# Setup of an AdaLN attention and expert block reordered: 29 warming matmuls, gate copies behind the gelus, FFN weights requested after the fourth projection, two rows of x to a partition

## The chip, the cores and the metric

The kernel runs on the 8 cores of one Trainium2 chip. Each core works on one of 8 batch elements, and the cores exchange nothing. A time is device microseconds of the slowest core.

## The reference

Each core computes, for its x of 512 tokens by 128 features and its conditioning vector c of 128:

```
mod = silu(c) @ wmod                       # six vectors of 128: sa, ca, ga, sb, cb, gb
ga, gb = sign(g) * max(|g|, 0.25)
h  = layernorm(x) * (1 + ca) + sa
q  = gelu(rope(h @ wqr + bqr))             # 16 heads of 8; the content parts of q and k have width 0
k  = gelu(rope(h @ wkr + bkr))
v  = gelu(h @ wkv + bkv) @ wv + bv         # through 32 latents
x  = x + ga * (causal_softmax(q k^T / sqrt(8)) v @ wo + bo)
h  = layernorm(x) * (1 + cb) + sb
scores = sigmoid(h @ gate_w^T)             # 16 experts, the top 8 by scores + expert_bias
x  = x + gb * (shared(h) + sum over the top 8 of combine * expert(h))
# expert and shared: (silu(h @ w_gate^T) * (h @ w_up^T)) @ w_down^T, all 128 wide
```

## The kernel before, in words

Every engine has one instruction stream, and the streams meet in semaphores. The head of each stream is written out by hand ("the setup"); behind it the streams follow an order that `work_orders()` (L1067 to L1216) works out in Python when the kernel is built.

**Setup.** SP issues all ten loads in a row (L245 to L254): x, the modulation block `mod_sb` (c and wmod), the projection block `proj_sb` (weights, biases and the identity), the rope tables, the mask, the gate weights wg, wv, the late block (wo, router), wu and wd. The last two and wg are 1088 KB each. x lies in four tiles; tile n holds tokens 128n to 128n+127, one row of 512 bytes a partition. DVE normalises x (L563 to L567: bn_stats, bn_aggr, three Newton steps on four values, and `normed`, L560, which scales four tiles), copies the modulation columns (L570, L571), and turns the transposed tiles into `hT` (L575) with scale and shift. Then it casts the identity twice (L577, L578), makes the signed gates (L581 to L588), and rotates (L593): four STTs, one for each projection, of which projections 0 and 1 (queries) are added by POOL (L290) and 2 and 3 (keys) by DVE (L606). ACT makes silu(c) (L370), copies the gates (L377, L378), then the gelus into `qk` and `qk_hi` (L382, L383) and the gelu of the latents (L388). DVE's `qk_lo` (L599) is the difference, so that two matmuls on rounded operands keep the precision. PE warms up with 13 matmuls (`keep_warm`, L782), makes four modulation columns (L789), transposes the normalised tiles (L795), makes the gates (L798), warms 3, runs the four projections and the latents (L803, L804) and warms 8. POOL clears `sel`, `vpad`, `mcol` and `ckv` (L272 to L275), waits for `proj_sb`, copies the identity into `sel` six times (L283), and clears quads 1 to 3 of `k_stack` (L286) with the rope add (L290) after the second of them.

**Attention.** The 16 heads form four quads. Queries and keys of a quad go through PE (L809, L810) into PSUM and are copied out by ACT (L392, L403, L410) and DVE (L618). `keys` of ACT and DVE need the clearing of their quad. The upper halves of the keys are laid out by four DMAs (L260), which queue behind the loads on SP. Each half of the tokens (h = 0, 1) and quad then has row tiles on PE (L843, L845) for DVE's maxima (L638); `split_max` (L651, L653) writes the maxima in two parts; `turn` (L853, L855) and ACT (L422) bring them into the queries; `col` tiles (L868) go through ACT's exp (L444), POOL's causal mask (L323) and PE's `attend` (L882).

**Experts.** Both halves run 17 experts (one shared): PE (L950 to L952), ACT's tanh (L468), DVE (L722, L731), PE's down (L967), ACT's weighing (L483), POOL's sum (L336). Gate and up weights are split in two parts first: ACT rounds them (`high_weights`, L435), POOL subtracts (`low_weights`, L310), six pieces each; POOL multiplies the down weights by the gate in three pieces (`gated_weights`, L316).

**The order.** `work_orders()` is a list scheduler. Each step has a cost in ns and the steps that it needs; a step's rank is the longest path behind it plus an amount from `FAVOUR` for its kind; among the steps that can start within 50 ns of the earliest, the highest rank goes first. Steps of one kind keep their order (`follows`). The stream of ACT has these lines for the wait that opens the copies of the gates and the one that opens the gelus:

```
act.wait_ge(pe_mods, 2)
act.activation(gates[:, :, :], b_gates, ACT.Copy).then_inc(act_gates, 1)
...
act.wait_ge((pool_rotated, dve_rotated)[t], 1)
act.activation(qk[:, t, :], rot[:, t, 0, :], ACT.Gelu).then_inc(act_gelu, 1)
```

## Time and profile before

| | us |
|---|---|
| three runs | 126.25, 126.69, 136.94 |
| median of the runs | 126.69 |
| profiled execution: span of its slowest core (core 3) | 125.1 |
| spans of its eight cores | 123.2 to 125.1 |
| PE, DVE, ACT, POOL busy in core 3 | 113.9, 91.8, 81.1, 69.5 |

The profiled execution's own device time is not recorded beside its span. Its span is 1.2 us under the fastest run and 1.6 us under the median. A span runs from the first to the last instruction of one core; a row of the timeline gives the start in us from the span's beginning, the duration in us, engine, line, operation and operands, and in brackets how long the engine had been idle and what released it. Durations of merged rows (x4) cover all of them. Ends of matmuls are modelled.

### The profile page before, as it was taken

The numbers are of one execution on the slowest core, as the hardware profiler recorded it, in microseconds if no ns is written. First come the engines' busy times: TensorE is split into PE (matmuls) and PEld (weight loads), VectorE is DVE, ScalarE is ACT, GpSimd is POOL, SyncE is SP. The second block draws the span as 40 slices with busy tenths as digits, with TensorE's granted clock in tenths as the row PEclk, the third lists the DMA queues.
The fourth block names the chain that finished last, engine by engine and source line by source line (L and its number), as shares of the span: only waits on it lengthen the run. The fifth ranks groups of instructions, "written<-read, shape, count | busy, mean of one in ns | idle before, by whom it ended". The sixth has DMA issues, their size and how long they took to land.

```text
span 125.1 us, 2563 instructions; the slowest of 8 cores (123.2 to 125.1 us)
## 1 busy us (share of the span) xinstructions
PE 113.9 (91%) x856; PEld 84.6 (68%) x856; DVE 91.8 (73%) x242; ACT 81.1 (65%) x199; POOL 69.5 (56%) x109
## 2 busy tenths in 40 slices
PE   5969985899859999999999999999999999999970
PEld 2256323463646666677656688899998989999960
DVE  5778985499999866757897785437876897777751
ACT  4052039999957145677664878748659977888860
POOL 8619379997897624305050230804677785556660
PEclk9986999999997799999999999999999999999998
DMA  2999992000340000000000000000000001000001
GB/s 84 161 299 308 317 337 123 0 5 3 74 96 0 0 3 5 0 0 0 0 5 0 0 5 0 3 0 5 0 0 0 3 5 42 0 0 0 5 0 42
DMA packets 2872, 6.03 MB, mean 48 GB/s; under 512 B 395, under 2 KB 2092, under 8 KB 2476
## 3 DMA queue, kind: packets, MB, share of 16 engines
q1 hardware_dynamic: 2860, 5.88, 16.2%
q8 instruction: 7, 0.11, 0.4%
q14 instruction: 5, 0.04, 0.1%
HBM read 5.09 MB, written 0.26 MB: 43 GB/s over the span
## 4 chain that ended last, share of the span: by engine, by line
PE 59%; DVE 13%; POOL 8%; issue 7%; DMA 5%; ACT 4%; SPq 1%; POOLq 1%; DVEq 0%
PE banks L868 10%; PE banks L967 9%; PE banks L882 9%; PE banks L843 8%; DMA proj_sb<-in_proj 5%; PE banks L950 5%; PE banks L952 5%; PE banks L951 5%; DVE mx L638 3%; POOL k_stack L286 3%; DVE k_stack L618 3%; PE banks L845 2%; DVE mcol L651 1%; PE banks L853 1%; ACT q_stack L392 1%
## 5 line engine op out<-in xcount | busy, mean ns | idle before, releaser
L336 POOL TENSOR_TENSOR xt<-xt,qk 128x256 f32<-128x256 f32 x33 | 24.2, 733 | 15.0 <-ACT qk L483 13.1
L638 DVE TENSOR_REDUCE mx<-banks 128x1 f32<-128x512 f32 (+3 forms) x44 | 26.6, 638 | 6.9 <-PE banks L845 6.6
L444 ACT ACTIVATE probs<-banks 128x384 f32<-128x384 f32 (+1 forms) x48 | 23.9, 526 | 11.3 <-PE banks L868 10.7
L323 POOL TENSOR_SCALAR_AFFINE_SELECT probs<-probs 128x256 f32<-128x256 f32 x32 | 12.8, 408 | 29.1 <-ACT probs L444 29.0
L967 PE MATMUL banks<-wd_raw,hid 128*128 128x128 f32 x136 | 20.7, 278 | 0.6 <-DVE hid L731 0.5
L483 ACT ACTIVATE qk<-banks,comb 128x128 f32<-128x128 f32 x62 | 19.3, 368 | 3.0 <-PE banks L967 1.3
L722 DVE SCALAR_TENSOR_TENSOR qk<-qk,banks 128x256 f32<-128x256 f32 x34 | 14.2, 417 | 8.0 <-ACT qk L468 8.0
L868 PE MATMUL banks<-qm_stack,k_stack 128*128 128x256 f32 x96 | 19.2, 301 | 0.2
L843 PE MATMUL banks<-k_stack,q_stack 128*128 128x512 f32 (+1 forms) x44 | 19.3, 468 | 0.0
L967 PEld LDWEIGHTS banks<-wd_raw,hid 128*128 128x128 f32 x136 | 17.8, 190 | 1.2 <-DVE hid L731 0.9
L731 DVE TENSOR_TENSOR hid<-qk,banks 128x256 f32<-128x256 f32 x34 | 14.2, 419 | 3.7 <-PE banks L967 1.3
L468 ACT ACTIVATE qk<-banks 128x256 f32<-128x256 f32 x34 | 13.1, 386 | 4.7 <-PE banks L952 2.6
L868 PEld LDWEIGHTS banks<-qm_stack,k_stack 128*128 128x128 f32 x96 | 14.3, 195 | 2.8 <-issue 1.2
L882 PE MATMUL banks<-probs,vpad 128*32 128x256 f32 (+1 forms) x192 | 12.6, 353 | 0.0
L782 PE MATMUL banks<-probs 128*128 128x512 bf16 x34 | 11.1, 465 | 1.3 <-DVE probs L518 1.3
L950 PE MATMUL banks<-qk_hi,wg_hi 128*128 128x256 f32 x34 | 12.1, 356 | 0.0
L845 PE MATMUL banks<-mask_sb,identb 128*128 128x128 bf16 (+2 forms) x44 | 11.5, 262 | 0.0
L843 PEld LDWEIGHTS banks<-k_stack,q_stack 128*128 128x128 f32 x44 | 8.9, 203 | 3.1 <-DVE mx L638 1.6
L952 PE MATMUL banks<-qk_hi,wu_hi 128*128 128x256 f32 x34 | 9.6, 281 | 0.0
L950 PE MATMUL banks<-qk_hi,wu_hi 128*128 128x256 f32 x34 | 9.5, 280 | 0.0
L951 PE MATMUL banks<-qk_hi,wu_lo 128*128 128x256 f32 x34 | 9.5, 280 | 0.0
L952 PE MATMUL banks<-qk_hi,wg_hi 128*128 128x256 f32 x34 | 9.5, 280 | 0.0
(126 smaller groups left out, 211.0 us busy)
## 6 DMA issues: line engine op xcount, KB each, us to landing
wg_raw<-in_wg SPq DMA_DIRECT2D x1, 1088.0 KB, 11.0
wu_raw<-in_wu SPq DMA_DIRECT2D x1, 1088.0 KB, 13.1
wd_raw<-in_wd SPq DMA_DIRECT2D x1, 1088.0 KB, 15.3
trig_sb<-in_trig SPq DMA_DIRECT2D x1, 512.0 KB, 8.4
k_stack<-trig_sb SPq DMA_DIRECT2D x4, 128.0 KB, 2.5
mod_sb<-in_mod SPq DMA_DIRECT2D x1, 384.5 KB, 5.3
proj_sb<-in_proj SPq DMA_DIRECT2D x1, 339.0 KB, 6.8
xt<-in_x SPq DMA_DIRECT2D x1, 256.0 KB, 3.1
```

What stands on the lines that cost most here:

```text
L336: pool.tensor_tensor(y, y, ye[:, n % 2, :], ALU.add).then_inc(pool_sum, 1)
L444: act.activation(dst, unit_tile(u)[:, 0:dst.shape[1]], ACT.Exp, scale=SCALE).then_inc(act_units, 1)
L483: ins = act.activation(ye[:, n % 2, cols], b_y(n)[:, cols], ACT.Copy, scale=comb[:, HN * h + t, e - 1:e])
L638: v.tensor_reduce(dst, tile_.rearrange("p (a c) -> p a c", a=dst.shape[1]), AX.X, ALU.max).then_inc(dve_rows, 1)
L722: v.scalar_tensor_tensor(out=th[:, n % 2, :], in0=th[:, n % 2, :], scalar=1.0, in1=b_gu(n)[:, 0:HT], op0=ALU.add, op1=ALU.mult).then_inc(d ...
L843: mm(dst, q_stack[:, g, m * P:cols], k_stack[:, g, heads[0]:heads[-1] + 1, 0:cols], start=True, stop=False, skip_group_check=True)
L868: last = mm(unit_tile(u)[:, HT * j:HT * (j + 1) - q0], k_stack[:, g, k % LANES, block * P:(block + 1) * P], qm_stack[:, quad(h, g) % 2, q0 ...
L882: last = mm(b_attn(h)[LANE * c:LANE * (c + 1), HT * gp + q0:HT * (gp + 1)], vpad[:, j, LANES * g + c, :], probs[h][:, g % 2, c, P_AT[h][j] ...
L950: mm(dst, hi[:, e, :], h2_hi[:, cols], start=(m == 0), stop=False, skip_group_check=True)
L951: mm(dst, lo[:, e, :], h2_hi[:, cols], start=False, stop=False, skip_group_check=True)
L952: last = mm(dst, hi[:, e, :], h2_lo[:, cols], start=False, stop=True, skip_group_check=True)
L967: last = mm(b_y(n)[:, P * t:P * (t + 1)], hid[:, n % 2, P * t:P * (t + 1)], wd_gb[:, n % NF, :], start=True, stop=True)
```

## The change

The loads are issued in another order and from two queues. x is laid out with two neighbouring rows to a partition in each half (1,024 bytes in one piece); `hT` is written back in token order, `back` reads every second column, and the stores follow the same layout. The modulation block comes in two loads: c with the first two modulations from ACT's queue, the other four behind the rope tables on SP. wg, wu and wd are issued only when four projections are done. POOL clears `sel` and quad 1 of `k_stack`, then copies the identity, clears `ckv` and `mcol`, adds the rope parts, and clears quads 2 and 3 last; ACT clears `vpad` ahead of silu(c). DVE copies two modulation columns ahead of `normed` instead of four behind it; the identity is cast by ACT behind `idle`; the signed gates stand behind DVE's low parts; ACT copies the gates and two modulation columns behind both gelus. The latents' gelu becomes a step of the planner. PE runs 13, 8, 4 and 4 warming matmuls, with the gates behind the latents. The planner gets other costs, other amounts in `FAVOUR`, a charge of 100 ns for a change of matmul shape, and the weights' landings as steps. It also looks only at the head of each kind of step.

```
-            sp.dma_start(xt[:, :, :], x.rearrange("(n p) e -> p n e", p=P)).then_inc(x_loaded, 16)
-            sp.dma_start(mod_sb[:, :], mod_in).then_inc(mod_loaded, 16)
+            sp.dma_start(xt[:, :, :].rearrange("p (h n) e -> p h n e", h=HALVES), x.rearrange("(h p n) e -> p h n e", p=P, n=HN)).then_inc(x_loaded, 16)
             sp.dma_start(proj_sb[:, :], proj_in).then_inc(proj_loaded, 16)
             sp.dma_start(trig_sb[:, :, :], trig).then_inc(trig_loaded, 16)
+            sp.dma_start(mod_sb[:, MOD_FIRST:MOD_COLS], mod_in[:, MOD_FIRST:MOD_COLS]).then_inc(gate_loaded, 16)
             sp.dma_start(mask_sb[:, :].bitcast(U16), mask).then_inc(mask_loaded, 16)
-            sp.dma_start(wg_raw[:, :, :], wg).then_inc(wg_loaded, 16)
             sp.dma_start(wv_sb[:, :], wv).then_inc(wv_loaded, 16)
             sp.dma_start(late_sb[:, :], late_in).then_inc(late_loaded, 16)
+            sp.wait_ge(pe_proj, 4)
+            sp.dma_start(wg_raw[:, :, :], wg).then_inc(wg_loaded, 16)
             sp.dma_start(wu_raw[:, :, :], wu).then_inc(wu_loaded, 16)
             sp.dma_start(wd_raw[:, :, :], wd).then_inc(wd_loaded, 16)
...
             pool.memset(sel[:, :, :, :].bitcast(F32), 0.0).then_inc(pool_zero, 1)
-            pool.memset(vpad[:, :, :, :], 0.0).then_inc(pool_zero, 1)
-            pool.memset(mcol[:, :, :].bitcast(F32), 0.0).then_inc(pool_zero, 1)
-            pool.memset(ckv[:, :], 1.0).then_inc(pool_ones, 1)
-            pool.wait_ge(pool_zero, 3)
+            pool.memset(k_stack[:, 1, :, :].bitcast(F32), 0.0).then_inc(pool_keys, 1)
+            pool.wait_ge(pool_zero, 1)
             pool.wait_ge(proj_loaded, 16)
...
                     pool.tensor_copy(dst, src).then_inc(pool_sel, 1)
-            for g in range(1, QUADS):
-                pool.memset(k_stack[:, g, :, :].bitcast(F32), 0.0).then_inc(pool_zero, 1)
-                if g == 2:
-                    pool.wait_ge(dve_rot, 2)
-                    pool.tensor_tensor(rot[:, 0, 0, :], rot[:, 0, 0, :], rot[:, 0, 1, :], ALU.add).then_inc(pool_rotated, 1)
+            pool.memset(ckv[:, :], 1.0).then_inc(pool_ones, 1)
+            pool.memset(mcol[:, :, :].bitcast(F32), 0.0).then_inc(pool_zero, 1)
+            pool.wait_ge(dve_rot, 2)
+            pool.tensor_tensor(rot[:, 0, 0, :], rot[:, 0, 0, :], rot[:, 0, 1, :], ALU.add).then_inc(pool_rotated, 1)
+            for g in range(2, QUADS):
+                pool.memset(k_stack[:, g, :, :].bitcast(F32), 0.0).then_inc(pool_keys, 1)
+            pool.wait_ge(act_zero, 1)
...
+            act.dma_start(mod_sb[:, 0:MOD_FIRST], mod_in[:, 0:MOD_FIRST]).then_inc(mod_loaded, 16)
+            act.memzero(vpad[:, :, :, :].rearrange("p n h w -> p (n h w)")).then_inc(act_zero, 1)
             act.wait_ge(mod_loaded, 16)
...
+            act.wait_ge(proj_loaded, 16)
+            act.activation(identr[:, :], ident, ACT.Copy).then_inc(act_const, 1)
+            act.activation(identb[:, :], ident, ACT.Copy).then_inc(act_const, 1)
             for t in range(2):
                 act.wait_ge((pool_rotated, dve_rotated)[t], 1)
...
+            act.wait_ge(pe_mods, 2)
+            act.activation(mods[:, 2:3], b_mod2[:, 0:1], ACT.Copy).then_inc(act_gates, 1)
+            act.activation(mods[:, 3:4], b_mod2[:, 1:2], ACT.Copy, bias=1.0).then_inc(act_gates, 1)
+            act.activation(gates[:, :, :], b_gates, ACT.Copy).then_inc(act_gates, 1)
+            act.activation(size[:, :, :], b_gates, ACT.Abs).then_inc(act_gates, 1)
...
+            dve.wait_ge(pe_mods, 1)
+            v.tensor_copy(mods[:, 0:1], b_mod[:, 0:1]).then_inc(dve_mods, 1)
+            v.tensor_scalar(mods[:, 1:2], b_mod[:, 1:2], 1.0, None, ALU.add).then_inc(dve_mods, 1)
             normed(xt, range(NT), *ln1)
...
-            v.tensor_copy(identb[:, :], ident).then_inc(dve_const, 1)
-            v.tensor_copy(identr[:, :], ident).then_inc(dve_const, 1)
...
             low_part(0)
             low_part(1)
+            signed_gates()
...
-            for k, m in enumerate((0, 1, 3, 4)):
+            for k, m in enumerate((0, 1)):
                 last = mm(b_mod[:, k:k + 1], wmod[:, m, :], cs_cols[:, 0:1], start=True, stop=True)
             last.then_inc(pe_mods, 1)
-            keep_warm(1)
+            keep_warm(8)
             pe.wait_ge(proj_loaded, 16)
...
             last.then_inc(pe_hT, 1)
+            keep_warm(4)
+            pe.wait_ge(dve_hT, 1)
+            for k in range(4):
+                mm(b_rot(k), wqkv[:, k, :], hT[:, :], start=True, stop=True).then_inc(pe_proj, 1)
+            pe.wait_ge(dve_mods, 2)
+            mm(b_kv[0:DC, :], proj_sb[:, PROJ_KV:PROJ_BQK], hT[:, :], start=True, stop=True).then_inc(pe_proj, 1)
+            pe.wait_ge(gate_loaded, 16)
+            for k, m in enumerate((3, 4)):
+                mm(b_mod2[:, k:k + 1], wmod[:, m, :], cs_cols[:, 0:1], start=True, stop=True)
             for k, m in enumerate((2, 5)):
                 last = mm(b_gates[:, k, :], cs_cols[:, :], wmod[:, m, :], start=True, stop=True)
             last.then_inc(pe_mods, 1)
-            keep_warm(3)
...
-            keep_warm(8)
+            keep_warm(4)
...
-    ("attend", 1): -24500, ("col", 0): 500, ("epilogue", 1): 9750, ("experts", 0): 500, ("experts", 1): -250, "gated_weights": 9500,
-    "keys": 4250, ("mask", 0): 500, ("mask", 1): 1250, "queries": 34500, ("route", 0): 2250, ("route", 1): -500,
-    ("row", 1): -1000, ("split", 1): 8000, ("turn", 0): 4000, "weigh": 250,
+    "flat": 19750, "gated_weights": -15500, "high_weights": -33000, "keys": 4500, "latents": 7250, "low_weights": -8000,
+    "queries": 127000, "sum": 2750, "values": 16750, ("attend", 0): 500, ("attend", 1): 31000, ("col", 0): 6500,
+    ("col", 1): 27250, ("epilogue", 0): 47250, ("epilogue", 1): 10750, ("exp", 0): 9000, ("exp", 1): 2250,
+    ("experts", 0): 2000, ("experts", 1): -49750, ("mask", 1): -13750, ("route", 0): -3500, ("split", 0): -500,
+    ("split", 1): -25250, ("turn", 0): 2750, ("turn", 1): 17500, ("xs", 0): -2000,
...
+    ckv = add("act", 660, ("latents",), ("act", ("queries", 0)))
+    landed = [add("sp", 4500, ("load_gate",)), add("sp", 3700, ("load_up",))]
+    landed.append(add("sp", 3700, ("load_down",)))
...
+            if eng == "pe" and orders[eng] and shape_of(step) != shape_of(orders[eng][-1]):
+                at = max(at, free[eng] + SWITCH)
```

## Rows read from the trace of the kernel before

All rows are of core 3, the slowest.

**Rows 1.** The page, its busy times and its chain that ended last (share of the span).

```profile
PE 113.9 (91%) x856; PEld 84.6 (68%) x856; DVE 91.8 (73%) x242; ACT 81.1 (65%) x199; POOL 69.5 (56%) x109
...
PE 59%; DVE 13%; POOL 8%; issue 7%; DMA 5%; ACT 4%; SPq 1%; POOLq 1%; DVEq 0%
```

**Rows 2.** Busy time by stage, the window form: stretch, length, busy and count by engine, clock, DMA.

```profile
28.00:37.00 9.00, 7.25 (x38) 4.15 (x37) 8.56 (x18) 8.01 (x18) 7.59 (x8) 1.00 0.26 59
...
37.00:45.00 8.00, 7.88 (x51) 5.47 (x51) 6.85 (x13) 2.73 (x6) 4.83 (x7) 0.79 0.00 1
...
45.00:80.00 35.00, 35.00 (x330) 24.69 (x333) 25.67 (x76) 24.25 (x54) 9.64 (x24) 1.00 0.01 2
...
80.00:120.00 40.00, 39.68 (x358) 38.05 (x351) 28.90 (x86) 31.17 (x96) 24.70 (x44) 1.00 0.02 5
```

**Rows 3.** The chain of waits in order of time (start, us, what), the setup.

```profile
10.26 3.45 POOL k_stack L286 x2
...
16.41 1.28 POOL probs L290
...
18.96 0.70 DVE qk_lo L599
...
20.54 1.09 ACT q_stack L392 x2
```

**Rows 4.** Timeline of the setup, VectorE.

```profile
3.90 0.87 DVE L537 BATCH_NORM_STATS2 stats<-xt 128x6 f32<-128x128 f32 x4 [0.56 <-DMA xt<-in_x]
...
7.41 1.11 DVE L560 TENSOR_SCALAR xn<-xt,mv,rstd 128x128 f32<-128x128 f32 x4
...
9.93 0.81 DVE L575 TENSOR_SCALAR hT<-banks,mods 128x512 f32<-128x512 f32 x1 [1.28 <-PE banks L795]
...
10.66 3.17 DVE L577 CAST identb<-proj_sb 128x128 bf16<-128x128 f32 x1
...
14.93 2.72 DVE L593 SCALAR_TENSOR_TENSOR probs<-banks,proj_sb,trig_sb 128x512 f32<-128x512 f32 x4
```

**Rows 5.** Timeline of the setup, the other engines.

```profile
1.26 4.76 PE L782 MATMUL banks<-probs 128*128 128x512 bf16 x13 [1.26 <-DVE probs L518]
...
4.29 0.52 POOL L274 MEMSET mcol<- 128x512 f32 x1
...
8.79 1.48 POOL L283 CAST sel<-proj_sb 128x128 fp32r<-128x128 f32 x6 [3.52 <-DMA proj_sb<-in_proj]
...
10.71 0.38 ACT L377 ACTIVATE gates<-banks 128x256 f32<-128x256 f32 x1 [2.31 <-PE banks L798]
...
11.74 3.60 PE L803 MATMUL banks<-hT,proj_sb 128*128 128x512 f32 x8
...
18.25 0.61 ACT L383 ACTIVATE qk_hi<-probs 128x512 fp32r<-128x512 f32 x1
```

**Rows 6.** The window form for the first loads: clock, DMA share and GB/s are the last columns.

```profile
0.00:6.58 6.58, 4.76 (x13) 1.63 (x13) 4.44 (x17) 1.29 (x2) 4.67 (x8) 1.00 0.64 129
...
6.58:8.66 2.08, 1.29 (x9) 0.99 (x9) 1.90 (x11) 1.79 (x3) 0.00 (x0) 0.92 0.96 297
...
9.00:10.00 1.00, 1.00 (x6) 1.00 (x5) 0.07 (x1) 0.00 (x0) 1.00 (x6) 0.50 1.02 287
```

**Rows 7.** Timeline around the second norm of half 1, VectorE's row then GpSimd's.

```profile
93.08 0.99 DVE L560 TENSOR_SCALAR xn<-xt,mv,rstd 128x128 f32<-128x128 f32 x2 [0.23 <-POOL rstd L353]
...
93.00 2.53 POOL L336 TENSOR_TENSOR xt<-xt,qk 128x256 f32<-128x256 f32 x3
```

**Rows 8.** Timeline of the ramp of attention: round weights on ScalarE, maxima parts, keys.

```profile
21.51 0.85 ACT L435 ACTIVATE wg_hi<-wg_raw 128x768 fp32r<-128x768 f32 x1
...
23.93 1.92 ACT L403 ACTIVATE k_stack<-banks,proj_sb 32x256 fp32r<-32x256 f32 x4
...
34.70 1.82 POOL L310 TENSOR_TENSOR wu_lo<-wu_raw,wu_hi 128x768 fp32r<-128x768 f32 x1
...
35.55 1.00 DVE L651 CAST mcol<-mx 128x8 fp32r<-128x8 f32 x1
```

More of the change, by code:

```diff
@@ L488, in _ @@
                     queries(step[1])
+                elif step[0] == "latents":
+                    latents()
                 elif step[0] == "keys":
@@ L583, in _ @@
[L583 to L588 removed]
+            v.tensor_scalar(hT[:, :].rearrange("p (h q n) -> p h q n", h=HALVES, n=HN), b_hT.rearrange("p (h n q) -> p h q n", h=HALVES, n=HN),
+                            mods[:, 1:2], mods[:, 0:1], ALU.mult, ALU.add).then_inc(dve_hT, 1)
@@ new lines, in signed_gates @@
+            def signed_gates():
+                dve.wait_ge(act_gates, 4)
+                v.tensor_scalar(sign[:, :, :], gates[:, :, :], 0.0, 2.0, ALU.is_ge, ALU.mult).then_inc(dve_gates, 1)
+                v.tensor_scalar(size[:, :, :], size[:, :, :], 0.25, None, ALU.max).then_inc(dve_gates, 1)
+                dve.wait_ge(dve_gates, 2)
+                v.scalar_tensor_tensor(out=gates[:, :, :], in0=sign[:, :, :], scalar=-1.0, in1=size[:, :, :],
+                                       op0=ALU.add, op1=ALU.mult).then_inc(dve_gates, 1)
+                dve.wait_ge(dve_gates, 3)
+                v.tensor_scalar(gates[:, 1, :], gates[:, 1, :], 0.5, None, ALU.mult).then_inc(dve_gates, 1)
@@ L1016, in _, with shape_of @@
                     down(step[1])
+SWITCH = 100
+def shape_of(step):
+    return step[0] if step[0] in ("attend", "cols") else "full"
 LATENCY = dict(pe=260, act=190, dve=180, pool=180, sp=180)
@@ L1177, in work_orders @@
     orders = {eng: [] for eng in ("pe", "act", "dve", "pool", "sp")}
-    free = dict(pe=0, act=600, dve=3000, pool=2200, sp=0)
+    free = dict(pe=0, act=2200, dve=2000, pool=4800, sp=0)
     end, ring, emptied = {}, [], {}
-    left = list(time)
-    while left:
+    queues = {}
+    for key in time:
+        queues.setdefault((key[0], key[1][0]), []).append(key)
+    while any(queues.values()):
         starts = {eng: [] for eng in orders}
-        for key in left:
+        for key in [queue[0] for queue in queues.values() if queue]:
             eng, step = key
@@ L1202, in work_orders @@
         eng, step = key
-        left.remove(key)
+        queues[eng, step[0]].pop(0)
         if eng == "pe" and ("values",) in orders[eng] and ("attend", 1, 0, 0) not in orders[eng] and at - free[eng] > 300:
```

73 lines of the change are left out of this document (29 added, 44 removed).

## The prediction

> **What bounds the kernel now.** I read the page first. PE is busy 113.9 of 125.1 us, and the chain that ended last is 59% PE [rows 1]. The windows by stage say where that is not so [rows 2]: from 37 us on PE is busy 7.88 of 8.00, 35.00 of 35.00 and 39.68 of 40.00, so that stretch, 83 us long, ends when its matmuls are done. From 28 to 37 PE works 7.25 of 9.00 and DVE 8.56: DVE, with the row maxima and key copies, sets the pace there. Ahead of that stands the setup, which the chain of waits shows as a string of single events and not as one engine's load [rows 3]. The reader should see four things in it: the projection block lands, POOL clears `k_stack` (3.45 us), POOL adds the rope parts at 16.41, and the first `qk_lo` starts at 18.96, so its end is 19.66 and the first query matmul can start at 19.8.
>
> DVE's own timeline says why the rope parts are so late [rows 4]. `hT` is done at 10.74. The first projection needs 0.9 us more, but the four rotations run only from 14.93, because the identity cast took 3.17 us. A copy of 128 values does not need that: the cast ended at 13.83, just after POOL's two clearings ended (10.26 + 3.45 = 13.71). DVE stood behind POOL. The same pair is seen twice more: the cast of `mcol` at 35.55 took 1.00 us and ended at 36.55, just after POOL's piece 34.70 + 1.82 [rows 8]; and two `normed` tiles that began 0.08 us behind POOL's sum took 0.99 us [rows 7], where four of them took 1.11 beside an idle POOL [rows 4]. The clearings kept DVE out without a break over both of them; between POOL's sums, which wait on one another, it got in.
>
> **The change, part by part.**
>
> *Rotations.* Casts and gates leave the way between `hT` and the rotations. If projections start right behind `hT`, the rotations follow them. Eight matmul records take 3.60 us [rows 5], or 0.90 a projection; a rotation takes 0.74 with its start (2.72 for four is 0.68 each) [rows 4]. PE becomes the pace there. The same holds for PE: the gates and three warming matmuls stood ahead of the projections, which began at 11.74 though `hT` was done at 10.74 [rows 4, 5]. Now only four warming ones stand there, issued behind the transposes and done while DVE writes `hT` (0.81 us), at either clock within 0.9 us of it.
>
> *The new head of POOL, and the rule against this change.* POOL now runs, from the landing of the projection block, six copies and two clearings with no wait between: 1.48 + 0.52 + 0.52 = 2.5 us [rows 5]. DVE reaches `normed` at 7.41 [rows 4], plus two copies of one column, some 0.3 us (an estimate: a quarter of 1.11 is 0.28 for a tile). By rows 4, 7 and 8 `normed` then waits for POOL's end. The Trainium skill (SBUF — State Buffer, "Who interferes with whom") says the same of copy, cast and tensor_scalar in the two-port mode: whichever of DVE and GpSimd starts first holds the shared pair for the whole instruction and the other one blocks. By that rule this edit turns a stall off one cast and onto `normed`; without it the setup would gain 1.5 us more (below, the first rival).
>
> When does the block land? Up to 6.58 us, when x and the modulation block were in, 6.58 x 129 GB/s = 849 KB had moved, of which these two were 656; up to 8.66, with the projection block, 1467 KB for 1003 [rows 6]. So 68 to 77% of the bytes were of the loads asked for first. Now x, a third of the modulation block and the projection block are 741 KB: 960 to 1090 KB by the same shares, at the rate of rows 6 at 7.0 to 7.4 us. If the slow first stretch was due to the many small pieces of x and the crowd behind it, at 297 GB/s from 2 us on it lands at 5.3. I take 6.6, nearer the measured end. Then: POOL 6.7 to 9.2; `normed` to 10.3; the last transpose and its signal 0.3; `hT` 10.6 to 11.4; projections 11.45 to 15.05 (before to 15.34); the second rotation done at 11.45 + 1.80 + 0.05 + 0.74 = 14.05; POOL's add 1.28 [rows 3], 15.35; two gelus 1.25 (17.69 to 18.96 before [rows 3]) to 16.6; `qk_lo` 0.70, 17.3. Before it was 19.66. **The setup gains 2.35 us**; with the landing at 5.3 it gains 3.6, at 7.4 1.6.
>
> *Behind the gelus.* ACT makes the second pair of gelus by 17.7 (0.61 and less each [rows 5]), then four copies: two at 0.38 [rows 5], two of one column at about 0.2 (an estimate, half of 0.38), in all 1.1. So the first copy of queries starts at 18.8 and not at 20.54 [rows 3]: 1.75 gained here only. The difference comes back at once: from 20.54 to 23.93, when ACT's keys began, it copied four queries (0.545 each [rows 3]) and two pieces of weights (0.85 each [rows 8]). The weights now land too late for that: wg is requested at 15.05 and needs 1088 KB at some 300 GB/s, so not before 19. ACT needs 18.8 + 2.2, waits some 0.5 for the keys' matmuls, and starts keys at 21.5: 2.4 gained. The rest of PE's new items (latents, columns, gates, four warming ones: 1.0 + 0.5 + 1.0 + 0.9, estimates from the same stretch) end about 18, near `qk_lo`, and hide behind ACT's copies. `signed_gates` on DVE waits for ACT's copies and ends about 20.2, before the keys need DVE; POOL's clearings of quads 2 and 3 (15.35 to 18.9) hide too.
>
> *Loads.* wg, wu and wd wait on SP behind projection four. Behind them on that queue stand only the keys' layout DMAs, which need the last keys near 29. Three loads of 1088 KB are 11 us: in by 27. Nothing there costs. The clearing of `vpad` by ACT (2,048 columns) is 2 to 2.3 us by 0.85 for 768; it is done near 4.5, and PE's 13 warming matmuls run to 6.02 anyway [rows 5]. Cost 0.
>
> *x with two rows to a partition.* `hT` reads its columns at a stride and `back` transposes every second column. Nothing in the trace prices a stride. From below 0, from above 0.4 for `hT` (half of 0.81) and 0.2 a half for `back`; I take 0, since DVE's row on PSUM reads one value at a time anyway.
>
> *The planner.* I can't read its new order from the diff. What it could win: the 1.75 us of idle PE in 28 to 37 [rows 2], of which the blocked cast at 35.55 is 0.8 [rows 8] and ACT's weight copies a part; and the clock of 0.79 in 37 to 45 [rows 2], which fell behind that idle time and costs up to 1.7 us of PE. What it could lose is of the same size. From -2.5 to +2.5; I take **-0.7**, the cast.
>
> *Sum.* 2.4 + 0.7 = 3.1 us off a span of 125.1: 122.0. The median of the three runs is 1.6 above that span, so **123.6 us**, 2.4% under 126.69.
>
> **Rivals.**
> (1) *`normed` doesn't wait*: its scale comes from two columns in SBUF, and the clearings may fall in a gap. Then it ends at 8.75 and the setup gains 3.9: 122.1, or 120.9 with the planner's best. For: the landing could be at 5.3 with POOL's run over at 7.8. Against: rows 7.
> (2) *The setup's gain is real and the middle gives it back*: the clock falls in the setup as before (0.50 at 9 to 10 us [rows 6]) but now over the projections, which would then take up to 7.2 us for 3.60; two us of overlap cost 1.0. Or the new order costs 1 us. 125.0 to 126.7. For: PE idles from 8.3 (6.02, four column matmuls, eight warming ones) to 9.5. Against: 29 warming matmuls.
> (3) *Slower*: POOL's pieces of weights, nine by the code and 1.82 us each [rows 8], stood in the ramp beside DVE. With the weights later and `FAVOUR` for them negative, they move among the masks and splits of half 1, where PE has no idle time. A split that begins behind a piece waits as at 35.55, 0.8 to 1.6 us, and a mask in a queue behind one holds an `attend`. There are four splits in half 1. The point from which it decides: over 3.1 us of such waits that PE can't fill; four at 1.4 us is 5.6, giving 129.2. For: `split` of half 1 lost its 8000. Against: PE has other matmuls in that stretch.
> (4) *The late loads only shift work*: the PE-bound stretch ends at the same time, because the first pieces of experts aren't ready. PE needs them only when half 0 is through attention, and the last load would be in at 27. Hardly.
>
> **How the numbers follow.** The forecast has 0.45, rival 1 0.20, rival 2 0.24, rival 3 0.09, rival 4 0.02. A difference of 2% (2.5 us) is about what a measurement of this kernel can tell from none. Faster by more needs under 124.2: three quarters of the forecast's own spread (121.8 to 125.0), all of rival 1: 0.54. Slower by more, over 129.2: 0.07, from rival 3's upper part. Within: 0.39. The range from 120.9 (rival 1 with the planner's gain) to 126.6 (rival 2) leaves out rival 3 and the outermost planner cases.
>
> **What would show it.** `sel` copies start at 6.7; four `normed` take over 1.11 us and end as POOL's clearing of `mcol` ends; rotations start within 1 us of the first projection; the first `qk_lo` ends near 17.3 and ACT's keys start at 21.5. If `normed` takes 1.11, rival 1 holds. PE's clock under 1.00 between 11 and 15 us shows rival 2; casts of `mcol` of over 0.8 us after 45 show rival 3. If the ACT keys start 2.4 us earlier and the end comes only 1 us earlier, the planner step is wrong.

## The result and the profile after

The changed kernel takes 133.09 us (median; 132.41 to 134.12), the kernel before, on the same chip, 127.09. The ratio is 1.050, 95% interval 1.042 to 1.057: slower by 5%, where the prediction had 123.6 us and a range of 120.9 to 126.6. The profiled execution took 132.41 us; its slowest core, core 0, has a span of 130.6, and all rows of the changed kernel below are of that core. In some executions of several kernels here, one of the four behind the 127.09 among them (136.94 us), a pair of cores or more (0 and 1, 2 and 3, and so on) shows a mean clock of 0.80 to 0.86 and a span 5 to 10% longer; unless said otherwise a ratio leaves such executions out, and where too few others are left, spans of the cores that kept their clock are given.

The setup did what was forecast. Timeline of the changed kernel's setup (start, us, engine, line, operation, operands; in brackets the idle time before and what ended it):

```profile
5.05 0.87 DVE L551 BATCH_NORM_STATS2 stats<-xt 128x6 f32<-128x128 f32 x4 [1.71 <-DMA xt<-in_x]
...
7.11 1.48 POOL L286 CAST sel<-proj_sb 128x128 fp32r<-128x128 f32 x6 [2.76 <-DMA proj_sb<-in_proj]
...
8.85 1.31 DVE L574 TENSOR_SCALAR xn<-xt,mv,rstd 128x128 f32<-128x128 f32 x4
...
10.66 0.81 DVE L588 TENSOR_SCALAR hT<-banks,mods 128x512 f32<-128x512 f32 x1 [0.51 <-PE banks L808]
...
11.53 3.70 PE L813 MATMUL banks<-hT,proj_sb 128*128 128x512 f32 x8
...
12.78 3.24 DVE L605 SCALAR_TENSOR_TENSOR probs<-banks,proj_sb,trig_sb 128x512 f32<-128x512 f32 x4 [1.30 <-PE banks L813]
...
14.38 1.27 POOL L292 TENSOR_TENSOR probs<-probs 128x512 f32<-128x512 f32 x1 [4.88 <-DVE probs L605]
...
16.93 0.69 DVE L611 TENSOR_TENSOR qk_lo<-qk,qk_hi 128x512 fp32r<-128x512 f32 x1 [0.19 <-ACT qk_hi L389]
...
18.65 1.08 ACT L404 ACTIVATE q_stack<-banks 128x512 fp32r<-128x512 f32 x2
...
21.58 0.47 ACT L415 ACTIVATE k_stack<-banks,proj_sb 32x256 fp32r<-32x256 f32 x1 [0.34 <-PE banks L827]
```

The identity cast is gone from DVE's way: the first rotation starts 1.25 us behind the first projection, the first `qk_lo` ends at 17.62 where it ended at 19.66 [rows 3], and ACT's keys start at 21.58 where they started at 23.93 [rows 8]. At that point the changed kernel is 2.35 us ahead. The other cores agree: ACT's keys start at 20.5 to 22.1 us over the eight, where they started at 23.6 to 25.3.

It is 5.5 us behind at the end. The windows by stage of the changed kernel (stretch, length, busy and count of PE, PEld, DVE, ACT, POOL, granted clock, DMA share, GB/s) say where:

```profile
28.00:37.00 9.00, 6.33 (x32) 4.13 (x33) 8.57 (x14) 6.39 (x15) 6.11 (x4) 0.96 0.32 82
37.00:45.00 8.00, 4.27 (x27) 2.71 (x27) 3.41 (x5) 2.42 (x5) 8.00 (x10) 0.50 0.00 1
45.00:80.00 35.00, 33.04 (x298) 24.58 (x298) 28.80 (x75) 20.38 (x45) 12.11 (x25) 0.93 0.00 1
80.00:120.00 40.00, 39.36 (x358) 37.28 (x357) 27.88 (x83) 30.78 (x93) 22.89 (x42) 1.00 0.02 5
```

Read them against [rows 2] by the counts of matmuls. From 80 on the pace is the same. From 28 to 37 there are 32 for 38, from 37 to 45 27 for 51, from 45 to 80 298 for 330: 6, 24 and 32 too few, at 0.19, 0.15 and 0.11 us each of the kernel before (7.25 / 38, 7.88 / 51, 35.00 / 330). That is 1.1 + 3.7 + 3.4 = 8.2 us; less the 2.35 gained, 5.9, against 5.5 by the spans. In the worst stretch POOL is the one engine that is busy all the time, and the clock is 0.50, the 1.2 GHz level.

POOL's timeline shows what it works on there:

```profile
21.40 1.27 POOL L307 TENSOR_TENSOR xn<-xt,mod_sb 128x512 f32<-128x512 f32 x1
30.89 5.12 POOL L321 TENSOR_TENSOR wd_raw<-wd_raw,gates 128x768 f32<-128x768 f32 x3 [8.21 <-DMA wd_raw<-in_wd]
35.95 1.82 POOL L315 TENSOR_TENSOR wg_lo<-wg_raw,wg_hi 128x768 fp32r<-128x768 f32 x1
37.72 1.81 POOL L315 TENSOR_TENSOR wu_lo<-wu_raw,wu_hi 128x768 fp32r<-128x768 f32 x1
39.48 1.49 POOL L328 TENSOR_SCALAR_AFFINE_SELECT probs<-probs 128x256 f32<-128x256 f32 x4
```

For 8.21 us it stands before the first `gated_weights` piece, whose down weights haven't landed. The three pieces and two `low_weights` pieces then run back to back, and only behind them the first causal masks. ACT had made the four `probs` that these masks clear long before, from 30.45 to 32.82 us:

```profile
30.45 0.87 ACT L456 ACTIVATE probs<-banks 128x384 f32<-128x384 f32 x2
...
31.93 0.89 ACT L456 ACTIVATE probs<-banks 128x384 f32<-128x384 f32 x2
```

PE and DVE in the same stretch, and DVE's second pair of this kind further on:

```profile
36.18 0.46 PE L870 MATMUL banks<-q_stack,identr 128*128 128x256 f32 x1 [2.52 <-DVE mcol L666]
...
41.12 1.51 PE L899 MATMUL banks<-probs,vpad 128*32 128x256 f32 x16 [3.73 <-POOL probs L328]
```

```profile
33.15 1.40 DVE L664 CAST mcol<-mx 128x8 fp32r<-128x8 f32 x1 [0.19 <-PE banks L872]
34.58 1.45 DVE L666 TENSOR_TENSOR mcol<-mx,mcol 128x8 fp32r<-128x8 f32 x1
...
37.99 1.58 DVE L664 CAST mcol<-mx 128x8 fp32r<-128x8 f32 x1
...
49.81 0.99 DVE L664 CAST mcol<-mx 128x8 fp32r<-128x8 f32 x1
50.83 1.45 DVE L666 TENSOR_TENSOR mcol<-mx,mcol 128x8 fp32r<-128x8 f32 x1
```

The first masks, 0.4 us each, came at 39.48, 6.7 us behind the last of the `probs` that they clear, because of their place in the queue. And the instructions of `split_max`, on eight values a partition, take 1.4 to 1.6 us three times out of four between 33 and 40 us, where each takes 0.17 at 27.3 us, beside a POOL that stands idle. So there are two kinds of stall: PE waits for masks behind late weights (3.73 us), and for maxima that DVE can't write while POOL works (2.52 us here, and 1.80 more at 50.6 us, behind the second pair). The clock falls behind the first of these waits (0.64 from 36 to 37 us) and is at 0.50 from 37 to 46 us.

The eight cores give one more comparison. The DMA issues and the spans, core 0 to 7: `wd` landed 14.7, 12.7, 11.1, 14.4, 14.1, 11.0, 12.2, 13.7 us behind its request, and the spans are 130.6, 127.8, 125.7, 129.9, 127.9, 125.4, 127.0, 128.2. The later a core's down weights, the longer its span, by some 1.2 us for 1 us (a line fitted to the eight points of this one execution; it shows that the two go together and no more).

### The profile page after: what moved, and what is told of

Read it like the earlier page. It is cut to its first block, busy times and chain, and to the rows that moved or that the text cites. A ratio compares the mean times of both kernels' runs of the same rounds, so it can differ in the third digit from the quotient of the medians.

```text
span 130.6 us, 2571 instructions; the slowest of 8 cores (125.4 to 130.6 us)
## 1 busy us (share of the span) xinstructions
PE 114.5 (88%) x857; PEld 86.9 (67%) x859; DVE 94.2 (72%) x240; ACT 84.3 (65%) x205; POOL 67.5 (52%) x108
## 4 chain that ended last, share of the span: by engine, by line
PE 54%; DVE 13%; POOL 12%; issue 11%; ACT 4%; DMA 3%; POOLq 1%; DVEq 0%
PE banks L885 10%; PE banks L899 9%; PE banks L984 8%; PE banks L860 6%; PE banks L967 5%; PE banks L969 5%; PE banks L968 4%; DMA xt<-in_x 3%; POOL wd_raw L321 3%; ACT qk L495 2%; PE banks L862 2%; POOL wg_lo L315 1%; POOL wu_lo L315 1%; DVE probs L605 1%; POOL xt L341 1%
## 5 line engine op out<-in xcount | busy, mean ns | idle before, releaser
L885 PE MATMUL banks<-qm_stack,k_stack 128*128 128x256 f32 x96 | 20.6, 318 | 0.0
L735 DVE SCALAR_TENSOR_TENSOR qk<-qk,banks 128x256 f32<-128x256 f32 x34 | 14.1, 417 | 8.3 <-ACT qk L480 8.1
L860 PE MATMUL banks<-k_stack,q_stack 128*128 128x512 f32 (+1 forms) x44 | 18.7, 460 | 0.2 <-ACT probs L456 0.2
L885 PEld LDWEIGHTS banks<-qm_stack,k_stack 128*128 128x128 f32 x96 | 15.5, 211 | 2.0 <-issue 1.2
L899 PE MATMUL banks<-probs,vpad 128*32 128x256 f32 (+1 forms) x192 | 11.6, 387 | 3.7 <-POOL probs L328 3.7
L899 PEld LDWEIGHTS banks<-probs,vpad 128*32 128x32 f32 x192 | 6.1, 120 | 7.3 <-issue 4.7
L969 PE MATMUL banks<-qk_hi,wu_hi 128*128 128x256 f32 x34 | 9.5, 280 | 0.0
## 6 DMA issues: line engine op xcount, KB each, us to landing
wd_raw<-in_wd SPq DMA_DIRECT2D x1, 1088.0 KB, 14.7
```

The source lines that it names most:

```text
L860: mm(dst, q_stack[:, g, m * P:cols], k_stack[:, g, heads[0]:heads[-1] + 1, 0:cols], start=True, stop=False, skip_group_check=True)
L885: last = mm(unit_tile(u)[:, HT * j:HT * (j + 1) - q0], k_stack[:, g, k % LANES, block * P:(block + 1) * P], qm_stack[:, quad(h, g) % 2, q0 ...
L899: last = mm(b_attn(h)[LANE * c:LANE * (c + 1), HT * gp + q0:HT * (gp + 1)], vpad[:, j, LANES * g + c, :], probs[h][:, g % 2, c, P_AT[h][j] ...
L969: last = mm(dst, hi[:, e, :], h2_lo[:, cols], start=False, stop=True, skip_group_check=True)
```

## The experiments

Every ratio is against the kernel before on the same chip, with its 95% interval. The runs named a, b, c and d ran on four different chips, each with the kernel before beside them; its cores at full clock have mean spans of 123.8 to 124.2 us on all four.

### First: the hold, the planner, POOL's three pieces

The wait for projection four on SP is called the hold, the new `FAVOUR` and costs the new order. `a1_no_hold`, the changed kernel without the hold:

```
-            sp.wait_ge(pe_proj, 4)
```

> The changed kernel, but SP requests wg, wu and wd right behind the late block instead of waiting for the fourth projection. Theory 1 (POOL's stream, whose first steps behind the setup are the three pieces of wd, waits for a late wd, the first masks and DVE's maxima parts stand behind it, PE runs dry at 37 to 41 us and its clock falls to 0.50): wd lands near 21 us, POOL starts on it at 22.7, keeps its nine pieces ahead as before, and the kernel comes to 122 to 124.5, ratio 0.96 to 0.98. Theory 2 (the new order of the planner is the loss, wherever wd lands): it stays at 130 or above, ratio over 1.02. Theory 3 (the strided x and the setup cost it): keys' copies of ACT start later than 21.6 and the ratio stays over 1.03.

`a2_old_order`, the same and the planner's costs and `FAVOUR` of before; the one step that is new to the setup is put in by hand:

```
+        orders["act"].insert(orders["act"].index(("queries", 1)) + 1, ("latents",))
```

> The setup of the changed kernel without the wait of the weight loads, and the planner of the kernel before (costs, FAVOUR, no shape charge), with the latents' gelu behind the second copy of queries. Theory 1: the setup gives its 2.35 us and nothing else moves: span 122.7 for 125.1, ratio 0.975 to 0.985. Theory 2: this is clearly faster than the same kernel with the new order, by over 3 us. Theory 3: no faster than before, ratio 0.99 to 1.03.

`a3_gated_late`, the changed kernel with its hold, `gated_weights` behind the last mask of half 0:

```
+        gated = [step for step in orders["pool"] if step[0] == "gated_weights"]
+        rest = [step for step in orders["pool"] if step[0] != "gated_weights"]
+        at = rest.index(("mask", 0, QUADS - 1, LANES - 1)) + 1
+        orders["pool"] = rest[:at] + gated + rest[at:]
```

> The changed kernel with its late weight loads, but POOL's three pieces of wd (gated_weights) stand behind the last mask of half 0 instead of ahead of everything. Theory 1: POOL no longer waits for wd; wg and wu land at 22 to 27 us, PE's dry stretch at 37 to 41 goes, the clock stays at 1.00, and the kernel comes to 122.5 to 126, ratio 0.965 to 0.995. Theory 2: 130 or above. If POOL's low parts alone still hold the masks back, it lies between, 126 to 130.

`a4_before_hold`, the kernel before with nothing but the hold (lines in between left out):

```
-            sp.dma_start(wg_raw[:, :, :], wg).then_inc(wg_loaded, 16)
             ...
+            sp.wait_ge(pe_proj, 4)
+            sp.dma_start(wg_raw[:, :, :], wg).then_inc(wg_loaded, 16)
```

> The kernel before with one edit: wg, wu and wd are requested behind the fourth projection, as in the changed kernel. Its POOL stream has a piece of wd first as well. Theory 1: the projections end 0.1 to 0.3 us later than in the changed kernel, wd lands at 26 to 31 us, POOL starts its pieces there instead of at 22, and the kernel gets 4 to 9 us slower, ratio 1.03 to 1.07. Theories 2 and 3: the wait costs little, ratio 0.99 to 1.01.

Measured: the hold alone makes the kernel before slower by 5.9% (134.33 us; 1.059, 1.052 to 1.067). POOL stands before the down weights here too, but that is not what PE waits for: in none of the eight cores does it wait for a mask. In the old order another first reader stands in the way, ACT, whose first two pieces of weights stand ahead of its last copies of queries and of its keys. ACT and then PE of the slowest core, core 3:

```profile
24.92 0.84 ACT L436 ACTIVATE wg_hi<-wg_raw 128x768 fp32r<-128x768 f32 x1 [2.87 <-DMA wg_raw<-in_wg]
...
28.28 1.97 ACT L404 ACTIVATE k_stack<-banks,proj_sb 32x256 fp32r<-32x256 f32 x4
...
30.16 1.81 POOL L317 TENSOR_TENSOR wd_raw<-wd_raw,gates 128x768 f32<-128x768 f32 x1 [7.70 <-DMA wd_raw<-in_wd]
```

```profile
26.30 0.79 PE L810 MATMUL banks<-qk_hi,sel 128*128 128x512 f32 x1 [3.48 <-ACT q_stack L393]
```

ACT's keys start at 28.28 where they started at 23.93 [rows 8]. So a4 prices the hold, but by ACT's queue; its theory had the size right (4 to 9 us) and the queue wrong, which is luck; POOL's queue is read from the changed kernel and, further below, from d3.

Without the hold the changed kernel (a1) took 128.1 us in the one execution of six in which all cores kept their clock, spans 123.5 to 126.3; the other five took 133.2 to 134.2. The 128.1 is 5 us less than with the hold, but not faster than before. Moving POOL's three pieces back (a3) gave 131.66 (1.036, 1.026 to 1.046), 1.4 us of the 6.0: POOL then stood 5.13 us before the first `wg_lo`, waiting for ACT's part. So this other order of the pieces did not mend it. `a2_old_order` gave 128.19 in its one such execution of five (the others 137.4 to 138.8), like a1, and left the planner open. Both missed their first theory (up to 124.5 us for a1, a ratio of 0.975 to 0.985 for a2), and a3 missed its own (122.5 to 126). What a1 and a2 lose is in DVE's timeline, here core 5 of a2, and was in no theory of mine at that point:

```profile
28.27 1.87 DVE L664 CAST mcol<-mx 128x8 fp32r<-128x8 f32 x1
30.18 1.72 DVE L666 TENSOR_TENSOR mcol<-mx,mcol 128x8 fp32r<-128x8 f32 x1
```

POOL's pieces run from 28.29 to 30.10 and from 30.07 to 31.86 beside them. Its PE then waited 1.99 us for `mcol`, and the clock was 0.50 from 34 to 39 us. Core 2 of the same execution, whose cast fell between two POOL pieces, took 0.17 us for it (its subtraction 1.67), kept 1.00 in this stretch and had the shortest span, 122.3 for 126.4.

### Second: a split that doesn't wait for POOL

The cast and the subtraction of `split_max` are put as reductions over one element or two, which read one input:

```
-        mx = sb("mx", [P, NT, LANES])
+        pair = sb("mx", [P, NT, LANES, 2])
+        mx = pair[:, :, :, 0]
...
-                v.tensor_copy(dst[:, :, :, MROW], mx[:, ns, :]).then_inc(dve_mcol, 1)
...
-                v.tensor_tensor(dst[:, :, :, MROW + 1], mx[:, ns, :], dst[:, :, :, MROW].bitcast(F32), ALU.subtract).then_inc(dve_mcol, 1)
+                v.tensor_reduce(pair[:, ns, :, 1].bitcast(F32R), pair[:, ns, :, 0:1], AX.X, ALU.max, negate=True).then_inc(dve_neg, 1)
...
+                v.tensor_reduce(dst[:, :, :, MROW], pair[:, ns, :, 1:2], AX.X, ALU.max, negate=True).then_inc(dve_mcol, 1)
...
+                    v.tensor_reduce(dst[:, :, :, MROW + 1], pair[:, ns, :, :], AX.X, ALU.add).then_inc(dve_mcol, 1)
```

It was put into four kernels: a2 (`b1_old_order_nolock`), the kernel before (`b2_before_nolock`), the changed one (`b3_after_nolock`) and a1 (`b4_no_hold_nolock`).

> The new setup, weights requested early, the old planner, and split_max written as three tensor_reduces over one input (the rounded maximum negated, negated back, and the sum of the pair) in place of a cast and a two-input subtraction; the result is the same. Theory A (in the ramp of attention DVE's two small instructions of split_max wait for POOL's 1.8 us pieces, up to 1.87 and 1.72 us in core 5 of the run without this edit; PE runs dry, its clock falls to 0.50 for six us, and the setup's 2.35 us are lost): each reduce takes under 0.25 us at any time, PE's clock stays at 1.00 from 28 to 45 us on nearly all cores, spans of 119.5 to 122.5 against 122.3 to 126.4, ratio 0.955 to 0.975. Theory B (the ramp is bound by something else, the maxima themselves or the keys' layout): spans as without the edit, ratio 0.99 to 1.01.

> The kernel before with split_max as three one-input tensor_reduces and nothing else. Theory A: the casts at 32.74 and 35.55 us lost 0.5 and 0.8 us to POOL there, and some cores lose clock at 39; 1 to 3 us faster, ratio 0.975 to 0.992. Theory B: same within 0.5%.

> The changed kernel, weight loads held back and new order, with split_max as three one-input tensor_reduces. Theory A: two delays stand apart. The lock (casts and subtractions of 1.40, 1.45, 1.58 us at 33 to 40 us) goes, but POOL still waits for wd until 26 to 31 us and the first masks still stand behind five pieces: 1.5 to 4 us faster than the changed kernel, 128.5 to 131.5 us, ratio 1.01 to 1.035. If the masks alone set it, no gain: ratio 1.045 to 1.055.

> The changed kernel with the weights requested early and split_max as three one-input tensor_reduces: the whole change without its held-back loads, and without the lock. Against the run with the old planner of the same call this prices the new order alone. Theory A: 121.5 to 124.5 us, ratio 0.955 to 0.98. If the new order is itself worse it is over 1 us slower than the one with the old planner; if better, 1 us faster.

Measured on the kernel before (b2): 125.35 us (0.987, 0.984 to 0.990), a gain of 1.6 us from three instructions. In what follows "the lock" is the waiting of the old cast and subtraction for POOL. The row of the group in b2 (count, busy and mean ns of one, idle before) and one of the eight beside a POOL piece show that they don't wait:

```profile
L655 DVE TENSOR_REDUCE mcol<-mx 128x8 fp32r<-128x8 f32 x8 | 1.3, 168 | 0.3
```

```profile
35.52 1.83 POOL L312 TENSOR_TENSOR wu_lo<-wu_raw,wu_hi 128x768 fp32r<-128x768 f32 x1
...
36.00 0.17 DVE L655 TENSOR_REDUCE mcol<-mx 128x8 fp32r<-128x8 f32 x1
```

The Trainium skill (SBUF — State Buffer, "Who interferes with whom") says that `tensor_reduce` never contends with GpSimd on this chip, while a cast in a two-port mode does, and an instruction with two inputs in SBUF does beside a GpSimd instruction that reads SBUF. The runs agree: 0.16 to 0.17 us for the reductions in b2, up to 1.87 for the cast and up to 1.72 for the subtraction in a2.

The other three missed what every theory expected. b1 took 134.96, b3 137.55 and b4 131.36 us (1.035, 1.030 to 1.040, from two executions in which all eight cores ran at 0.83). Counted over all executions, 34 of 40 cores of b1, 32 of 40 of b4 and 12 of 32 of b3 have a mean clock of 0.81 to 0.86; in the profiled execution of b4 the 0.81 sets in between 15 and 17 us and lasts to the end. Two windows of it, core 1, the slowest:

```profile
11.00:15.00 4.00, 3.88 (x11) 1.44 (x8) 2.57 (x4) 0.00 (x0) 0.57 (x1) 1.00 0.99 329
...
60.00:120.00 60.00, 60.00 (x500) 54.90 (x490) 40.03 (x125) 40.70 (x115) 27.08 (x51) 0.81 0.01 3
```

The Trainium skill (TensorE: Matmul & The Clock Gate, "Seeing it yourself") tells of a peak-current limit that takes a die to 13/16 of the clock once three of its cores run dense matmuls. The level agrees, 0.81; that a whole die goes does not, since in one execution of b4 cores 4 and 5 kept 1.00 while 6 and 7 of the same die ran at 0.83.

The cores that kept their clock suggest what the kernels would do: 117.2 to 118.5 us in b4 (one at 120.0), 120.0 to 121.5 in b1. So without the lock the new order is some 2.7 us better than the old one. And b1's cores, with the new setup and its warming, are some 1.8 us ahead of b2's (121.0 to 123.5), with the old ones. What took the clock was open.

### Third: thirteen warming matmuls, and the planner alone

`c1_no_hold_nolock_13` is b4, and `c4_after_13` the changed kernel, with the first 13 warming matmuls alone, as the kernel before began:

```
-            keep_warm(8)
...
-            keep_warm(4)
...
-            keep_warm(4)
```

The setup of the kernel before has 25 of them (13, 1, 3 and 8).

`c3_before_new_order` is the kernel before with the planner's costs and `FAVOUR` of after, and `c2_before_new_order_nolock` the same with the split of the second batch.

> New setup and order, weights requested early, lock-free split_max, and only the first 13 warming matmuls of the setup (8, 4 and 4 taken out). With all 29 most cores' granted clock went to 0.81 at 15 to 16 us and stayed there to the end (spans 128.7), while cores that kept 1.00 had 117.3 to 118.5. Theory L (eight cores that keep TensorE dense through the setup bring on that level): without the 16 the cores idle between 7 and 11 us, some fall to 0.50 for three us, none goes to 0.81; spans 118 to 122, ratio 0.94 to 0.97. Theory M (the projections and what follows bring it on, with or without warming): still 0.81, 131, ratio over 1.02.

> The kernel before with two edits: the new planner (costs, FAVOUR, shape charge, the weights' landings) and lock-free split_max; setup and loads as before. Undisturbed cores of the last call put the new order 2.7 us ahead of the old one (117.3 to 118.5 against 120.0 to 121.5). Theory N (the new order is good where POOL isn't kept waiting): spans 119 to 121 against 122.3 with the old order, ratio 0.96 to 0.975. If the new order only suits the new setup: ratio 0.985 to 1.01.

> The kernel before with the new planner alone. Theory N with the lock: the three pieces of wd and the low parts stand in the ramp as before, splits wait for POOL by chance, ratio 0.985 to 1.01. If the new order is the loss of the changed kernel: 1.03 or more.

> The changed kernel with only its first 13 warming matmuls (8, 4 and 4 taken out). If warming is worth nothing here: as the changed kernel, 132 to 134 us, ratio 1.04 to 1.055. If it keeps the projections at full clock: 1 to 3 us slower, since a fall to 0.50 lands on them (7.2 us for 3.6). If the dense setup was itself harmful, 1 us or more faster.

| kernel | us | ratio | interval |
|---|---|---|---|
| c1: changed, no hold, new split, 13 | 123.04 | 0.966 | 0.960 to 0.973 |
| c2: before, new order, new split | 123.19 | 0.968 | 0.961 to 0.974 |
| c3: before, new order | 131.66 | 1.036 | 1.030 to 1.041 |
| c4: changed, 13 | 134.13 | 1.058 | 1.049 to 1.067 |

c3 is the planner's share by itself: 3.6% slower, in a kernel whose setup and loads are those of before. c2 says why: with a split that POOL can't hold up, the same order is 3.2% faster than the kernel before, and 2 us faster than b2. The new order puts POOL's pieces where DVE splits. c3's POOL and then its DVE, from the timeline (core 6):

```profile
33.90 1.84 POOL L310 TENSOR_TENSOR wu_lo<-wu_raw,wu_hi 128x768 fp32r<-128x768 f32 x1 [1.04 <-ACT wu_hi L435]
...
37.15 1.81 POOL L310 TENSOR_TENSOR wg_lo<-wg_raw,wg_hi 128x768 fp32r<-128x768 f32 x1
```

```profile
34.10 1.68 DVE L653 TENSOR_TENSOR mcol<-mx,mcol 128x8 fp32r<-128x8 f32 x1
...
37.74 1.25 DVE L651 CAST mcol<-mx 128x8 fp32r<-128x8 f32 x1
```

The subtraction ends at 35.78, when POOL's piece, 33.90 + 1.84, is done. c3's windows behind these waits, for [rows 2]:

```profile
37.00:45.00 8.00, 6.76 (x40) 4.59 (x38) 5.61 (x11) 3.50 (x8) 4.87 (x6) 0.59 0.00 1
45.00:80.00 35.00, 33.03 (x301) 24.71 (x300) 29.29 (x76) 21.27 (x47) 11.49 (x23) 0.95 0.01 2
```

The two instructions are 1.5 and 1.1 us longer than beside an idle POOL, less than the 4.6 us by which c3's span is longer (129.7 for 125.1). By the counts c3 is 11 and 29 matmuls short in these windows, at 0.15 and 0.11 us each 1.7 + 3.1 us, of which PE's idle time is 3.2 us (1.24 + 1.97, where the kernel before had 0.12).

c1 loses the 0.81: its cores have mean clocks of 0.963 to 0.971 and no such stretch. It pays for that over the projections, with a clock of 0.51 from 11 to 15 us in its slowest core. And c1 and c2 differ only in the setup and its loads: 123.0 and 123.2 us, mean spans 119.8 and 120.3. So without its later warming the new setup is worth half a microsecond; in b4's undisturbed cores, with it, some 2.2 (118.1 for 120.3). c4 shows that the 16 later warming matmuls neither caused nor mended what was lost in the changed kernel: 134.1 beside 133.1, with intervals that overlap.

### Fourth: the square, and how many warming matmuls

By then the hold (a4) and the lock (b2, c3 against c2) were each shown on the kernel before. `d3_hold_nolock_13` is c1 with the hold, `d4_lock_13` c1 with the split of before, so that with c1 and c4 the two form a square in the changed kernel. `d1_13_8` is b4 with 13 and 8 warming matmuls and without both fours, `d2_13_4_4` with 13 and both fours, without the eight.

> As the kernel with early weights, lock-free split_max and 13 warming matmuls (0.966), with the second group of 8 put back: 13 and 8, no fours. Theory L (density up to the queries brings on the clock of 0.81): the 8 fill the gap from 7 to 8.5 us, so the projections run at 1.00; if the gaps behind (before the transposes end, before the first queries) are enough, no core goes to 0.81 and spans are 117.5 to 119.5, ratio 0.94 to 0.955; if not, 131, ratio 1.03.

> The same with 13, 4 and 4: only the group of 8 between the first columns and the transposes is out. If it is the group of 8 that keeps the clock at 1.00 through the transposes: the clock falls to 0.50 for three us at 8 to 12 us on most cores, as with 13 alone, no 0.81, ratio 0.96 to 0.975. If the fours bring on 0.81: 131, ratio 1.03.

> Held-back weight loads without the lock, 13 warming matmuls: with the three others (0.966 with neither, 1.058 with both) it fills the square of the two causes where no core shows 0.81. POOL still waits for wd until 26 to 31 us and the first masks still stand behind five pieces, until 35 to 40 us. Theory A: 127 to 130 us, ratio 1.00 to 1.025, the masks the price. If the lock was all: 0.97.

> Early weights with the lock (cast and subtraction as in the changed kernel), 13 warming matmuls. The new order puts three pieces of wd and the low parts in a row on POOL, and the new order alone in the kernel before cost 3.6%. Theory A: ratio 1.02 to 1.05. If the new setup avoids the collisions by its timing: 0.97 to 0.99.

| changed kernel, 13 warming matmuls | split without the lock | split of before |
|---|---|---|
| loads in a row | 0.966 (c1, 123.0 us) | 1.037 (d4, 131.3 us; 1.030 to 1.045) |
| loads held | 1.033 (d3, 131.2 us; 1.026 to 1.039) | 1.058 (c4, 134.1 us) |

Either one costs some 8 us alone, both together 11, and taking either one out of the changed kernel gives back only some 3. The same square with all 29 warming matmuls can be read from the cores that kept their clock, as mean spans: 118.1 us with neither (b4, 8 cores), 125.2 with the lock (a1, 34), 125.1 with the hold (b3, 20), 128.4 with both (the changed kernel, 32). So the two causes weigh the same and overlap. Why they overlap is a reading and not shown by a run of its own: whichever stalls PE first in the ramp, the other falls partly into the same hole. d3 shows the hold without any lock, core 0, its POOL, its PE and a window:

```profile
32.92 5.14 POOL L323 TENSOR_TENSOR wd_raw<-wd_raw,gates 128x768 f32<-128x768 f32 x3 [7.09 <-DMA wd_raw<-in_wd]
```

```profile
43.17 1.51 PE L900 MATMUL banks<-probs,vpad 128*32 128x256 f32 x16 [5.28 <-POOL probs L330]
```

```profile
37.00:45.00 8.00, 2.59 (x23) 1.72 (x24) 2.29 (x6) 2.11 (x5) 8.00 (x9) 0.81 0.02 4
```

PE works 2.59 of 8 us, POOL all of them, and the wait for masks, 3.73 us in the changed kernel, is 5.28 us here. At 131.2 us d3 is outside its own theory (127 to 130): the hold cost more than I had put on it.

`d1_13_8` took 121.87 us (0.964, 0.957 to 0.970), 11 us under the changed kernel and 5 under the one before, and in none of its four executions did a core go to 0.81; its ratio missed the theory (0.94 to 0.955). `d2_13_4_4` had 122.3 in two executions and 131.7 to 132.6 in four, with two to six cores at 0.82. It has as many warming matmuls as d1, 21; the eight that are placed behind the transposes and the gates, where PE would otherwise rest, go with the low clock in four of six executions on this chip, the eight ahead of the transposes in none of four. Windows of d1, core 3, around the setup:

```profile
11.00:15.00 4.00, 3.33 (x5) 1.54 (x6) 1.37 (x2) 0.00 (x0) 0.00 (x0) 0.57 1.00 311
15.00:20.00 5.00, 4.52 (x18) 2.20 (x17) 4.02 (x6) 2.72 (x8) 4.02 (x3) 1.00 0.85 299
```

This core pays for it with a clock of 0.57 over the projections. Counted over all kernels here, executions in which some core went to 0.80 to 0.86: with 29 warming matmuls and loads in a row 19 of 21 (a1, a2, b1, b4); with 29 and the hold four of 12 (all of b3, none of the changed kernel and of a3); with 13, or 13 and 8, none of 20; with the setup of before and its 25, six of 48. So b4 against c1 and d1, which differ in nothing but these matmuls, says that they bring the 0.81 on; but the three ran on three chips, and the counts show that the hold has a part in it too. Why is not shown, and whether it is their number, their place or what loads beside them stays open.

## Why the prediction was wrong

*The setup.* Every time that it named came within 0.5 us: `sel` copies 7.11 (6.7 forecast), `normed` done 10.16 (10.3), projections from 11.53 (11.45), second rotation and POOL's add 14.38 (14.05), `qk_lo` 17.62 (17.3), queries 18.65 (18.8), ACT's keys 21.58 (21.5). Part of that was luck. `normed` was to start at 7.7 and wait for POOL until 9.2; it started at 8.85, because x landed 1.15 us later than before (5.05 for 3.90 [rows 4]), and then hardly waited: four tiles took 1.31 us beside POOL's clearings for 1.11 [rows 4], and some of the Newton steps 0.20 to 0.24 for 0.16 beside its copies. A late load stood in for the wait. In core 3, where x was in at 4.66, four tiles took 1.98 us, so the wait is real but not the one forecast; over the eight cores they took 1.10 to 1.98. The stride of `hT` costs nothing: 0.81 us, as before. At the end of the kernel the setup's 2.4 us are there only with the warming matmuls and at full clock (b4's undisturbed cores against c2's, 2.2 us); with 13 of them c1 against c2 keeps 0.5.

*The loads: "Nothing there costs." This step failed.* It gave 27 us for the last landing, which was 30.8 in core 0 and 27 only in the best core, and looked on SP's queue for who stands behind. The one that stands behind is on POOL: in the new order the pieces of `wd` come first, and masks and `low_weights` are queued behind them. Rival 4 had asked whether PE needs the *experts'* weights by then; it had to ask which *queue* holds their first reader. d3 against c1 (1.033 for 0.966, 8.1 us) shows its price without the lock; a4 (+5.9%) shows that the old order pays as well, there by ACT's queue.

*The planner: −0.7 us. This step failed too, in sign.* c3 puts it at +4.4 us (131.66 less 127.28, the median of the kernel before beside it at full clock), outside the stated ±2.5. The mechanism was in hand: the cast of [rows 8] stood behind POOL's piece for 0.8 us, and I counted its removal as the gain. I didn't ask what it would cost if the new order brought more of POOL's 1.8 us pieces beside the eight casts and eight subtractions, and I took the subtraction as free of it. Rival 3, at 0.09, is this mechanism, with its four waits put into half 1 at 129.2 us; its sign, a cast of over 0.8 us after 45, came once (0.99 us at 49.81, with 1.45 for the subtraction behind it), but three of the five long ones sat in the ramp of half 0, at 33 to 40 us, where PE has little other work and the clock falls as well. The chance of 0.07 for slower rested on the wrong place.

*The clock.* Each step was priced at the clock of before. It is the smaller part of the loss: from 28 to 80 us PE was idle for 8.4 us in the changed kernel and for 1.9 before (by the windows above and [rows 2]), 6.5 of the 8.2 us of lost work, which leaves 1.7 us for the lower clock.

*Rivals 1 and 2.* `normed` hardly waited, as rival 1 had it, but x was late by as much. The clock didn't fall over the projections (1.00 from 11 to 15 us in all eight cores), and that was the warming matmuls' doing: with 13 of them a core of c4 ran from 12 to 16 us at 0.50. So rival 2's cause was absent, but its second half, a gain given back in the middle, came more than three times over (8.2 us for 2.35).

*A sum.* The lower end of the range, 120.9, was to be rival 1 with the planner's best. By its own terms, 126.7 less 3.9 less 2.5, it is 120.3; the result is far from either.

## What to carry to other kernels

When loads are delayed, look up the first instruction that reads each of them on every engine and what is queued behind it, not only when the bytes are needed in the end: it was POOL's in one order of work and ACT's in the other. When an order of work is made anew, look at which of GpSimd's long instructions land beside short VectorE copies and two-input operations; put as reductions, the short ones didn't wait, at 0.17 us each. An order is only as good as that: the same new order was 3.6% slower with the lock and 3.2% faster without it, so change the two together. The new split by itself gained 1.3%.

## What the runs showed of the hardware

A short VectorE instruction can lose the whole of a GpSimd instruction beside it, and the next one too. In a2 a cast and a subtraction of eight values took 1.87 and 1.72 us, each until the end of one POOL piece of 1.8 us: the cast got in at the boundary between two pieces that follow each other without a gap. The identity cast did not get in at such a boundary; it took 3.17 us over two clearings [rows 4]. No run here says when the one happens and when the other.

Warming can cost more than it gives. b4, whose undisturbed cores finished in 117.2 to 118.5 us (one at 120.0), took 128.7 on the others, at a granted clock of 0.81 from 15 us on. The fastest kernel here, d1, is b4 with eight warming matmuls less, on another chip.

The third of three loads of 1088 KB, requested at the same point of the program, landed 11.0 to 14.7 us after its request, depending on the core, with all eight loading at once.
